# Attention outputs as the first value plus weighed differences, with the differences made by adding transfers

## The diff under test

Since the four weights of a query sum to 1, the output is also v0 + w1 (v1 - v0) + w2 (v2 - v0) + w3 (v3 - v0). The kernel after computes it so. ScalarE writes -v0 of each stream beside the values; GpSimd issues transfers that add it to v1, v2 and v3 in place (`differ`), one for the real stream, two for the imaginary one. ScalarE copies v0 into the last quarter of the scratch row, once for each stream and set. VectorE's product has 1536 columns instead of 2048; the two sums stay. `add_values` waits for the differences before its first product, and no longer repeats waits that an earlier call has had. The scratch row of a set is now chosen by stream, not by token. In GpSimd's program the three transfers stand behind the second loads of the weight sums 0 and 1 and ahead of those of 2 and 3.

```diff
@@ -294,6 +294,11 @@
     return (m.z[:, :] if ri == 0 else m.late[:, 0, :]).rearrange("p (n d) -> p n d", n=N)
 
 
+def first_value_negated(m, ri):
+
+    return m.rows[:, ri, :]
+
+
 def small_result(m, name, n):
 
     ri = STREAMS.index(name[2])
@@ -365,6 +370,11 @@
 def scratch(m, n):
 
     return m.prod[:, :] if n % 2 == 0 else m.late[:, 1, :]
+
+
+def value_scratch(m, f, ri):
+
+    return m.prod[:, :] if f and ri else m.late[:, 1, :]
 
 
 def pair_room(m, j, at):
@@ -913,6 +923,22 @@
         act.wait_ge(s.mag2_made, f + 1)
         nc.scalar.activation(m.mag[:, :], m.mag2[:, :], ACT.Sqrt).then_inc(s.mag_made, 1)
 
+    def minus_first_value(ri):
+
+        done(("v_" + STREAMS[ri], 0))
+        nc.scalar.activation(first_value_negated(m, ri), bank(m, ("v_" + STREAMS[ri], 0)), ACT.Copy,
+                             scale=-1.0).then_inc(s.first_negated, 1)
+
+    def copy_first_value(f, ri):
+
+        if f == 0 and ri == 0:
+            done(("v_r", N - 1))
+        elif (f, ri) == (2, 1):
+            act.wait_ge(s.weights_made, 2)
+        else:
+            act.wait_ge(s.out_done, output_index(0, 1) if f == 0 else output_index(1, 1))
+        nc.scalar.copy(value_scratch(m, f, ri)[:, (N - 1) * D:N * D], value_of(m, ri)[:, 0, :]).then_inc(s.first_copied, 1)
+
     def exponential(f):
         act.wait_ge(s.shifted, f + 1)
         nc.scalar.activation(m.mag2[:, :], m.mag[:, :], ACT.Exp, scale=HD ** -0.5).then_inc(s.exp_made, 1)
@@ -1023,19 +1049,25 @@
                     encoded_hi(STREAMS.index(name[2]), N - 1)
 
 
-    for n in range(N):
+    minus_first_value(0)
+    take_small("v_r", 0)
+    for n in range(1, N):
         take_small("v_r", n)
     magnitude(0)
+    minus_first_value(1)
     take_small("v_i", 0)
     exponential(0)
+    copy_first_value(0, 0)
     for n in range(1, N):
         take_small("v_i", n)
     out_turned(0, 0)
+    copy_first_value(0, 1)
     out_turned(0, 1)
     take_attention(0, 0)
     out_turned(1, 0)
     take_attention(0, 1)
     out_turned(1, 1)
+    copy_first_value(2, 0)
     take_attention(1, 0)
     take_attention(1, 1)
     seed(0)
@@ -1044,6 +1076,7 @@
     exponential(1)
     take_z(0)
     out_turned(0, 2)
+    copy_first_value(2, 1)
     out_turned(0, 3)
     take_z(1)
     take_attention(0, 2)
@@ -1302,13 +1335,18 @@
 
     def add_values(n, ri):
 
-        prod, place = (m.late[:, 1, :] if n < 2 else scratch(m, n)), output_index(ri, n)
-        dve.wait_ge(s.small_taken, small_index("v_" + STREAMS[ri], N - 1) + 1)
-        dve.wait_ge(s.weights_made, n // 2 + 1)
-        if place > 1:
+        prod, place = value_scratch(m, n // 2 * 2, ri), output_index(ri, n)
+        if n == 0:
+            dve.wait_ge(s.values_differ[ri], 16 if ri == 0 else 32)
+        if place % 4 == 1:
+            stepped()
+            dve.wait_ge(s.weights_made, n // 2 + 1)
+        else:
             dve.wait_ge(s.out_done, place - 1)
-        stepped()
-        step(nc.vector.tensor_tensor(heads_of(prod), heads_of(value_of(m, ri)), spread_weights(m, n), ALU.mult))
+        step(nc.vector.tensor_tensor(heads_of(prod[:, 0:(N - 1) * D]), heads_of(value_of(m, ri)[:, 1:N, :]),
+                                     spread_weights(m, n), ALU.mult))
+        if n % 2 == 0:
+            dve.wait_ge(s.first_copied, n // 2 * 2 + ri + 1)
         stepped()
         step(nc.vector.tensor_tensor(prod[:, 0:2 * D], prod[:, 0:2 * D], prod[:, 2 * D:4 * D], ALU.add))
         stepped()
@@ -1507,13 +1545,13 @@
 
 def heads_of(ap):
     if len(ap.shape) == 2:
-        ap = ap.rearrange("p (n d) -> p n d", n=N)
+        ap = ap.rearrange("p (n d) -> p n d", d=D)
     return ap.rearrange("p n (h d) -> p (n h) d", h=HEADS)
 
 
 def spread_weights(m, n):
 
-    return m.weights[:, n, :, None].to_broadcast([P, N * HEADS, HD])
+    return m.weights[:, n, HEADS:N * HEADS, None].to_broadcast([P, (N - 1) * HEADS, HD])
 
 
 def pool_program(nc, pool, io, m, s):
@@ -1551,10 +1589,20 @@
         pool.wait_ge(s.sum_loaded[n], 16)
         pool.dma_start(weight_sum_of(m, n), io.units[STORED[U_OF["int_i", n]]], accum_op=ALU.add).then_inc(s.sum_loaded[n], 16)
 
+    def differ(ri, first, end):
+
+        pool.wait_ge(s.first_negated, ri + 1)
+        pool.wait_ge(s.small_taken, small_index("v_" + STREAMS[ri], end - 1) + 1)
+        pool.dma_start(value_of(m, ri)[:, first:end, :], first_value_negated(m, ri)[:, None, :].to_broadcast([P, end - first, D]),
+                       accum_op=ALU.add).then_inc(s.values_differ[ri], 16)
+
     first_of_sum(0)
     first_of_sum(1)
     second_of_sum(0)
     second_of_sum(1)
+    differ(0, 1, N)
+    differ(1, 1, N - 1)
+    differ(1, N - 1, N)
     for n in range(2, N):
         first_of_sum(n)
         second_of_sum(n)
@@ -1594,6 +1642,9 @@
     s.diagonals_made = one("diagonals_made")
     s.gelu_done = one("gelu_done")
     s.guess2_made = one("guess2_made")
+    s.first_negated = one("first_negated")
+    s.first_copied = one("first_copied")
+    s.values_differ = [one("values_differ" + ri) for ri in STREAMS]
     s.guessed = one("guessed")
     s.h_hi = one("h_hi")
     s.h_lo = one("h_lo")
```

## The program it belongs to

```python
mag = jnp.sqrt(ar ** 2 + ai ** 2 + 1e-08) * HD ** (-0.5)
w = jax.nn.softmax(mag, axis=-1)                  # over the 4 keys m: the weights of a query sum to 1
out_r = jnp.einsum('bhnm,bhmd->bhnd', w, vr)      # d = 64, h = 8, n = m = 4
out_i = jnp.einsum('bhnm,bhmd->bhnd', w, vi)
attn_r = out_r @ Wo_r.T + bo_r
attn_i = out_i @ Wo_i.T + bo_i
```

## The kernel as it stood

| what | value |
|---|---|
| time, median of 3 runs | 435.56 us (431.32 to 441.8) |
| the profiled execution's own time | 432.76 us |
| its span on the slowest core | 430.7 us |
| TensorE (PE) busy | 388.9 us, 90% |
| VectorE (DVE) busy | 323.5 us, 75% |
| ScalarE (ACT) busy | 245.8 us, 57% |
| GpSimd (POOL) busy | 27.2 us, 6% |
| the chain that ended last | PE 40%, DMA 24%, DVE 21%, ACT 9% |
| GpSimd's DMA queue (q0) | 13.99 MB, 13.9% of 16 engines |
| SyncE's DMA queue (q1) | 94.90 MB, 66.2% of 16 engines |

### Profiler output for the unedited kernel

One profiled execution on the slowest core, in us unless ns is written; L12 is line 12 of the kernel. 1 busy time (PEld: TensorE's weight loads), 2 busy tenths in 40 slices (PEclk: granted clock), 3 DMA queues, 4 the chain that ended last, 5 costly groups with the idle time before them and its releaser, 6 DMA issues.

```text
span 430.7 us, 4315 instructions; the slowest of 8 cores (424.2 to 430.7 us)
## 1 busy us (share of the span) xinstructions
PE 388.9 (90%) x1625; PEld 291.6 (68%) x1625; DVE 323.5 (75%) x269; ACT 245.8 (57%) x319; POOL 27.2 (6%) x37
## 2 busy tenths in 40 slices
PE   0799999789997997799999899999999899989986
PEld 0666777567775786578887688886774476676746
DVE  1678787878879897638997786989998967199430
ACT  1656666688787988575666784243324366530242
POOL 4510000000000002000000001301001000000000
PEclk9999999999999999999999899999999999999999
DMA  7999999999999999912999994999955992795000
GB/s 187 335 330 332 333 344 338 319 339 325 339 326 340 325 312 274 344 65 80 285 328 342 348 333 132 196 323 288 332 115 143 300 347 88 223 309 127 0 1 2
DMA packets 17206, 109.30 MB, mean 254 GB/s; under 512 B 2361, under 2 KB 2510, under 8 KB 4514
## 3 DMA queue, kind: packets, MB, share of 16 engines
q1 hardware_dynamic: 13922, 94.90, 66.2%
q0 software_dynamic: 2976, 13.99, 13.9%
q10 hardware_dynamic: 288, 0.13, 0.2%
HBM read 106.92 MB, written 0.00 MB: 248 GB/s over the span
## 4 chain that ended last, share of the span: by engine, by line
PE 40%; DMA 24%; DVE 21%; ACT 9%; issue 5%; SPq 1%; DVEq 0%; ACTq 0%
PE banks L538 25%; DMA raw<-in_units 24%; PE banks L550 7%; DVE lo L1145 5%; ACT hi L851 4%; PE banks L651 3%; DVE late L1311 3%; ACT full L872 2%; DVE prod L1221 2%; PE banks L566 1%; DVE late L1313 1%; PE banks L797 1%; DVE full L1217 1%; DVE real L1217 1%; PE banks L685 1%
## 5 line engine op out<-in xcount | busy, mean ns | idle before, releaser
L1145 DVE TENSOR_TENSOR lo<-raw,hi 128x2048 fp32r<-128x2048 f32 x70 | 159.4, 2289 | 46.1 <-ACT hi L851 45.9
L851 ACT CAST hi<-raw 128x2048 fp32r<-128x2048 f32 x70 | 133.4, 1913 | 63.2 <-DMA raw<-in_units 63.1
L538 PE MATMUL banks<-hi,x 128*128 128x512 f32 x256 | 66.6, 403 | 15.2 <-ACT hi L851 15.2
L538 PEld LDWEIGHTS banks<-hi,x 128*128 128x128 f32 x256 | 48.0, 192 | 28.0 <-issue 18.0
L538 PE MATMUL banks<-hi,h 128*128 128x512 f32 x256 | 65.9, 401 | 0.6 <-ACT hi L851 0.6
L538 PEld LDWEIGHTS banks<-hi,h 128*128 128x128 f32 x256 | 48.2, 191 | 10.9 <-issue 1.0
L538 PE MATMUL banks<-hi,s_t 128*128 128x512 f32 x192 | 50.9, 402 | 0.0
L538 PEld LDWEIGHTS banks<-hi,s_t 128*128 128x128 f32 x192 | 36.5, 191 | 9.0 <-ACT banks L901 0.3
L538 PE MATMUL banks<-lo,x 128*128 128x512 f32 x128 | 36.9, 410 | 4.2 <-DVE lo L1145 3.7
L538 PE MATMUL banks<-lo,h 128*128 128x512 f32 x128 | 34.8, 394 | 1.9 <-DVE lo L1145 1.9
L1221 DVE TENSOR_TENSOR prod<-qk 128x2048 f32<-128x2048 f32 x12 | 27.5, 2289 | 10.8 <-ACT qk L906 10.1
(11 more groups left out here) (166 smaller groups left out, 393.9 us busy)
## 6 DMA issues: line engine op xcount, KB each, us to landing
raw<-in_units SPq DMA_DIRECT2D x83, 1024.0 KB, 12.2
sums<-in_units POOLq DMA_DIRECT2D x10, 1024.0 KB, 10.4
home<-in_units SPq DMA_DIRECT2D x5, 1024.0 KB, 14.4
z<-in_x SPq DMA_DIRECT2D x4, 256.0 KB, 11.5
z<-in_bias_rows POOLq DMA_DIRECT2D x4, 256.0 KB, 10.7
raw<-in_x SPq DMA_DIRECT2D x1, 1024.0 KB, 7.9
qk<-qk POOLq DMA_DIRECT2D x1, 1024.0 KB, 8.9
qk<-qk POOLq DMA_DIRECT2D x4, 256.0 KB, 6.9
```

Source lines behind the costliest of these rows:

```text
L538: product = nc.tensor.matmul(out, stationary[:, of, c * P:(c + 1) * P], w[part][:, c, :], start=start and here == (passes[0], 0), stop=sto ...
L851: nc.scalar.copy(split_of(m, u)[0], raw_of(m, u)).then_inc(s.hi_done, 1)
L1145: return nc.vector.tensor_tensor(out, whole, hi.bitcast(F32), ALU.subtract)
```

## Expected

VectorE was taken to bound the stretch: the first set ends 14 us late, less 1.5 us in the second set, so 12.5 us on the profiled 432.8, given as 445.5. It predicted 446 us, range 437 to 453.

## Timing with the edit

New time over old: 1.0519, so slower.

The changed kernel is slower: 456.36 us (455.12 to 460.71, 4 runs) beside 438.68 us (431.32 to 447.68, 4 runs) for the kernel before. The ratio is 1.0519, with a 95% interval of 1.0389 to 1.065: 455.94 us, the median of three runs, beside 433.44 us, the mean of two. In some executions, whatever the kernel, the cores of one die show a lower granted clock and the time is some per cent longer; the ratios leave these out, and where the differences stand first on GpSimd's queue, in two experiments, nearly all executions were such, so that only cores 0 to 3 are read there and no times. The profiled runs took 455.12 and 432.76 us.

The account below looks back on a forecast made before the run.

Parts of the forecast that it names:

- Where the wait arises: VectorE's first product of the first set: it waits for real differences issued behind the second load of weight sum 1.
- the landing of the real differences at about 309 us: GpSimd's queue: 0.75 MB within the chip lands sooner than the 1 MB transfer before, which landed at 314.15 us.
- The stall expected: VectorE's first product starts at 309 us instead of 292.69, a stall of 16 us.
- The imaginary differences land in time: Issued next after the real ones, they should have landed by 317 us, after two real calls of about 3.8 us.
- The shorter products: On VectorE, a product falls from 2.29 to 1.76 us; eight save 4.2 us, dropped waits perhaps 0.5 us more.
- VectorE bound the stretch: Waits follow VectorE almost without a gap from 292.69 us to 310.76, and on to the sums of the second set.
- the second set: VectorE's second set of products and sums gives 1 to 2 us of the saving, because TensorE takes over behind it.
- The strongest way to the other side: Small transfers overtake the weight sums, landing by 297 us; VectorE regains some 4 us lost; kernel ends at 434 us.

## Afterwards

### Why the prediction was wrong

**The main cause of the outcome.** The changed kernel is slower by 5.2% because VectorE waits 24.8 us for the adding transfer that makes the real differences. With the three transfers and that wait left out the kernel took 426.3 us, 0.9956 of the kernel before. The wait is long because the transfer lands 21.6 us behind its issue (21.0 to 24.2 over the cores), and runs took this apart. Put first on GpSimd's queue, with the 1 MB loads of weights on SyncE's queue held back, it landed after 7.4 us. First on its queue but beside SyncE's loads it took 13.1 to 18.8 us by core (four cores read). Behind the 2 MB of GpSimd's own loads but with SyncE's held back it took 14.1 to 15.7 us. Only both together give the 21 to 24.

**Where the wait arises: right.** The prediction placed the loss at the first product of the first set, behind the second loads of the weight sums, with a transfer that lands long after VectorE is ready. It is there, on all eight cores. Moving the three transfers ahead of both second loads cut the wait from 24.8 to 13.7 us, and the kernel took about 439 us, 2.4% more than the kernel before on the same chip instead of 5.2%.

The Trainium skill ("DMA: Bandwidth & Descriptors", section "Queues, rings and completion order") says that each DMA engine goes round between the queues it has work for, at the granularity of packets. The rows of the kernel after agree: with packets of 7.5 KB on both queues, 204 and 206 of them moved 1.54 and 1.50 MB in 11 us.

**The step that failed: the landing of the real differences at about 309 us.** It came at 315.6 us, 6.6 us later: 3.8 by the landing behind the issue and 2.8 by a later issue. The estimate took the 22.9 us that a transfer of 1 MB had needed in the same place in the kernel before, and cut it to 17.8 because this one is 0.75 MB and stays on the chip. It needed nearly as long as the larger one, 21.6 us, and up to 24.2 on other cores. Its 0.75 MB took some 8 us to move once the 2 MB in front were through, where the last 1 MB of the kernel before had passed in less than 6. Its fewer bytes bought little. What staying on the chip is worth beside SyncE's loads, no run shows. It is made of pieces of 2 KB, since the negated first value is 512 floats, while the loads beside it are made of pieces of 7 to 8 KB, and while both queues had work the turns went by piece: from 307 to 312 us GpSimd's queue moved 171 packets and SyncE's 175, but 0.35 MB against 1.28. A smaller transfer of small pieces is thus no faster beside large ones. The issue was late too on the slowest core, at 294.0 us and 3.2 us behind the end of VectorE's last weights. The issue at this place in the kernel before, which the estimate went by, was at 291.24 us, 1.4 us ahead of them. The stall expected was 16 us; the wait became 24.8, since VectorE was also ready 1.9 us sooner in this profile.

**The imaginary differences land in time: right.** The first imaginary product followed without a wait, here and with the transfers moved further ahead on their queue. Only in one run did it wait, for 12.3 us: the one with the transfers first on their queue, in which SyncE's loads, held back until the real differences had landed, then moved together with the imaginary ones.

**The shorter products: right in size, but little of it counts.** A product takes 1.76 us, as predicted, and VectorE is busy for 4.5 us less. The prediction had VectorE bound the stretch, and 1 to 2 us of this gained in the second set. VectorE did finish that set 1.8 us sooner after the first, but TensorE did not gain: from its first turn of an output to its sum products of the second pair of tokens it took 60.4 us before (298.77 to 359.20) and 60.7 after (319.45 to 380.12). The first of these sum products, before and after, from TensorE's timeline:

```profile
359.20 5.32 PE L550 MATMUL banks<-sums,attn 128*128 128x512 f32 x16
...
380.12 5.32 PE L560 MATMUL banks<-sums,attn 128*128 128x512 f32 x16
```

With the three transfers left out it was 58.9 us (290.87 to 349.79), 1.5 less than before. The next point says where those 1.5 us went.

**A term the sum left out: TensorE's clock.** TensorE stood idle for 23.7 us behind the wait, and came back at a lower clock. These rows are from the kernel after, by stretch (us, busy of each engine, then granted clock, DMA share and GB/s), and from TensorE's timeline:

```profile
297.00:319.40 22.40, 0.00 (x0) 0.00 (x0) 3.68 (x3) 0.00 (x0) 1.40 (x2) 0.55 1.06 280
319.40:325.00 5.60, 5.55 (x12) 2.86 (x13) 5.40 (x4) 1.76 (x5) 0.86 (x1) 0.68 0.24 99
...
319.45 1.12 PE L576 MATMUL banks<-identity,qk 128*128 128x128 f32 x4 [23.75 <-DVE qk L1353]
320.36 4.90 PE L695 MATMUL banks<-raw 128*128 128x512 f32 x8
```

The same two pieces of TensorE's work in the kernel before, behind an idle time of 0.78 us and at a granted clock of 1.00:

```profile
298.77 0.63 PE L566 MATMUL banks<-identity,qk 128*128 128x128 f32 x4 [0.78 <-ACT late L906]
299.23 3.60 PE L685 MATMUL banks<-raw 128*128 128x512 f32 x8
```

Eight products took 4.90 us instead of 3.60, and four turns 1.12 instead of 0.63: together 1.8 us. It is so on every core: the eight products took 4.7 to 6.2 us in the kernel after and 3.60 on all eight cores before. In the first stretch the mean of 0.55 is close to half, the lower of the two levels (1.2 of 2.4 GHz); in the second, 0.68 is a mix of both.

**The sum.** Followed on TensorE, between the profiled spans of 430.7 and 453.3 us: 23.0 us more idle time before the first turn of an output (23.75 instead of 0.78), 0.2 us more from there to the sum products of the second pair, 1.7 us more in the rest, less 2.3 us by which the values were done sooner in that run (295.70 instead of 297.99). That is 22.6 us, all of the difference. The 1.7 us lie in sixteen products near the end and the turns behind them, at a mean granted clock of 0.74 from 440 to 445 us. The sixteen products, before and after:

```profile
420.91 2.02 PE L797 MATMUL banks<-turned,raw 128*128 128x128 f32 x16 [0.77 <-ACT turned L1115]
...
441.81 3.19 PE L807 MATMUL banks<-turned,raw 128*128 128x128 f32 x16 [0.77 <-ACT turned L1148]
```

Four of the eight cores of the kernel after have these 1.7 us, and two of the kernel before (3.06 us for the same products on core 1), so they are not the change's own: the slowest core was one that had them.

The prediction had 12.5 us (and 432.8 plus 12.5 is 445.3, not the 445.5 that it gives). Of the 10.1 us between, 6.6 are the late landing, 1.7 the second set, where 1.5 us were to be gained and 0.2 were lost, and 1.7 the end. The strongest way to the other side, that the small transfers overtake the weight sums, did not happen: they started only behind them.

### What to carry to other kernels

Before work is moved from an engine to a transfer, look at what that queue holds at the moment of the issue and what the other queues move beside it, and take the landing from there, not from the bytes: here 0.75 MB took 7.4 us alone, 13 to 19 beside 1 MB loads and 21 to 24 behind 2 MB more. Small pieces get few bytes per turn beside large ones. And ask first what the saved time can buy: VectorE had 4.5 us less to do, and without any wait the kernel gained about 2, since TensorE had that stretch nearly full.

### What was not expected of the hardware

- Two queues shared the DMA engines by packets, not by bytes, as long as both had work: 171 and 175 packets from 307 to 312 us in the kernel after, at 0.35 and 1.28 MB. With equal sizes the bytes were equal too (1.54 and 1.50 MB). With the differences first on their queue it was 178 to 174 on one core and 403 to 407 on another.
- Beside SyncE's loads a transfer first on GpSimd's queue moved next to nothing for 5 to 6 us behind its issue (4 packets to SyncE's 215 in one stretch of 5 us). With those loads held back it started in less than 2 us. The cause stays open.
- Adding transfers within the chip in pieces of 2 KB moved 204 GB/s with the engines to themselves (1.02 MB in 5 us, with SyncE's loads held back).
- After an idle time of 23.7 us TensorE worked its first 5.6 us at a mean granted clock of 0.68 and lost 1.8 us, as long as VectorE had gained in the set behind it.
